# One engine or two for the rounding of the FP4 layers in a six-layer kernel on eight cores

## The chip, the cores and the metric

The kernel runs on the 8 cores of one Trainium2 chip. Each core works on one row of the batch (512 tokens of 128 numbers) with all the weights, and the cores exchange nothing. The metric is the device time in microseconds (us) of the slowest core. The engines are named as the profile names them: PE is the matrix engine (TensorE), DVE is VectorE, ACT is ScalarE, POOL is GpSimd, SP starts transfers.

## The reference

Six residual layers run one after the other, each behind a layer norm without weights: a half-step MLP, an attention with latent keys, the same MLP, an FP4 feed-forward layer, a second attention, and the same FP4 layer again.

```python
x = x + 0.5 * L0_ffn(layernorm(x));  x = x + L0_attn(layernorm(x))
x = x + 0.5 * L0_ffn(layernorm(x));  x = x + 0.5 * L1_ffn(layernorm(x))
x = x + L1_attn(layernorm(x));       x = x + 0.5 * L1_ffn(layernorm(x))

def fp4_quant_dequant(x):            # blocks of 16 along the last dimension
    scale = max(max(|xb|) / 6, 1e-12)
    xn = xb / scale
    return nearest_of([0, .5, 1, 1.5, 2, 3, 4, 6], |xn|) * sign(xn) * scale

def _L1_ffn_ref(x, w_gate, w_up, w_down):     # 128 -> 352 -> 128
    gate = fp4_linear(x, w_gate);  y = fp4_linear(x, w_up)   # both sides quantised
    return fp4_linear(silu(gate) * y, w_down)
```

## The kernel before

The 512 tokens of a core are four tiles of 128 tokens (partitions). Each layer is worked on in two halves, a = 0 and 1, of two tiles each (`HT` = 2). Every engine has its own program, written out by hand, and the engines meet only at semaphores; nothing but these programs sets the order. The layers are numbered 0 to 5, and the FP4 layers are 3 and 5.

An FP4 layer quantises four pieces of work, called units. Unit 0 and unit 1 are the normalised input of half 0 and half 1: two tiles of 128 numbers in each partition, so 2 x 8 = 16 blocks. Unit 2 and unit 3 are the product silu(gate) * up of half 0 and half 1: two tiles of 352 numbers, 2 x 22 = 44 blocks. The text calls them x0, x1, h0 and h1.

`fp4_quantise` is what DVE does for a unit. First come six steps for the scale: the largest magnitude of each block (L1006), the scale (L1010), its inverse (L1014), the division (L1017, called `xn`), the exponent of each number (L1023) and the constant for the rounding made from it (L1028, called `mg`). Each of the six is one instruction for each tile, tile 0 then tile 1, and each waits only for the instruction two before it. Then comes the rounding: add `mg`, subtract `mg`, multiply by the scale. Before the change the rounding is split by blocks. POOL takes the first `POOL_BLOCKS` = 8, 12, 30 and 14 blocks of the four units in `fp4_round` (L1074, L1076, L1078), DVE the rest, as one instruction for each of the three steps (L1034, L1036, L1038), each waiting for the one before it. Semaphore `pq` counts POOL's steps, `dr` DVE's finished roundings and `dq` DVE's steps.

PE turns the rounded numbers (`fp4_turn` L243 for x0 and x1, `fp4_turn_product` L964 for h0 and h1, six transposes each for the latter), multiplies them by the gate and up weights (L951) or by the down weights (L974). The function `rounded` holds the waits ahead of each tile's transposes. ACT copies turned tiles from the accumulators to SBUF (L249, L992, L993) and makes silu (L984). DVE makes the product (`fp4_product`, L1056) and the residual (`fp4_residual`, L1065). `warm` (L189) is a run of matmuls whose result nobody reads, put where PE would otherwise have nothing to do.

The order on DVE in an FP4 layer is: norm and x0, the residual of the layer before for half 1 (L300 in layer 3, L823 in layer 5), norm and x1, product and h0, product and h1, residual of half 0, residual of half 1; in layer 3 the norm of layer 4 follows each residual.

Of the kernel before, what the change touches and what calls it, by code (L numbers as in the profile page):

```python
# [16 lines left out]
P = 128  # L17
# [10 lines left out]
FI = 352  # L28
# [99 lines left out]
class Fp4Sems(LayerSems):  # L128
    def __init__(self, sem, i):
        LayerSems.__init__(self, sem, i)  # L130
        self.pq = sem(f"l{i}_pq")
        self.dq = sem(f"l{i}_dq")
        self.dr = sem(f"l{i}_dr")
        self.gu = sem(f"l{i}_gu")
        self.sg = sem(f"l{i}_sg")
        self.hm = sem(f"l{i}_hm")
        self.ht = sem(f"l{i}_ht")
        self.hT = sem(f"l{i}_hT")
        self.dn = sem(f"l{i}_dn")
# [760 lines left out]
def unit_x(a):  # L900
    return a
# [5 lines left out]

UNIT_BLOCKS = (HT * D // BLK,) * 2 + (HT * FI // BLK,) * 2  # L910
POOL_BLOCKS = (8, 12, 30, 14)
SCALE_STEPS = 12


def on_vector(unit):
    return POOL_BLOCKS[unit] < UNIT_BLOCKS[unit]


def steps_before(unit):

    return sum(SCALE_STEPS + 2 * on_vector(u) for u in range(unit))


def roundings(unit):

    return sum(on_vector(u) for u in range(unit + 1))


def rounded(pe, s, unit):

    def tile(n):
        if n == 0 or POOL_BLOCKS[unit] > UNIT_BLOCKS[unit] // HT:
            pe.wait_ge(s.pq, 3 * unit + 3)
        if POOL_BLOCKS[unit] < (n + 1) * UNIT_BLOCKS[unit] // HT:
            pe.wait_ge(s.dr, roundings(unit))
    return tile


# [58 lines left out]
def fp4_quantise(dve, s, unit, ready, src, xn, q, out):  # L997


    nb = src.shape[1] // HT  # L1000
    tiles = tuple(enumerate((slice(0, nb), slice(nb, 2 * nb))))
    n = steps_before(unit)
    for h, i in tiles:
        if ready is not None:
            ready(h)
        dve.tensor_reduce(q.scale[:, i], src[:, i, :], AX, ALU.max, apply_absolute_value=True)\  # L1006
           .then_inc(s.dq, 1)
    for h, i in tiles:
        dve.wait_ge(s.dq, n + (h + 1))
        dve.tensor_scalar(q.scale[:, i], q.scale[:, i], 1.0 / 6.0, 1e-12, ALU.mult, ALU.max)\  # L1010
           .then_inc(s.dq, 1)
    for h, i in tiles:
        dve.wait_ge(s.dq, n + (h + 3))
        dve.reciprocal(q.inv[:, i], q.scale[:, i]).then_inc(s.dq, 1)  # L1014
    for h, i in tiles:
        dve.wait_ge(s.dq, n + (h + 5))
        dve.tensor_tensor(xn[:, i, :], src[:, i, :],  # L1017
                          q.inv[:, i].unsqueeze(2).to_broadcast([P, nb, BLK]), ALU.mult)\
           .then_inc(s.dq, 1)
    for h, i in tiles:  # L1020

        dve.wait_ge(s.dq, n + (h + 7))
        dve.tensor_scalar(q.mg[:, i, :].bitcast(U32), xn[:, i, :].bitcast(U32), 0x7F800000, None,  # L1023
                          ALU.bitwise_and).then_inc(s.dq, 1)
    for h, i in tiles:

        dve.wait_ge(s.dq, n + (h + 9))
        dve.tensor_scalar(q.mg[:, i, :], q.mg[:, i, :], 1.0, MAGIC, ALU.max, ALU.mult)\  # L1028
           .then_inc(s.dq, 1)
    if not on_vector(unit):  # L1030
        return
    i = slice(POOL_BLOCKS[unit], 2 * nb)
    dve.wait_ge(s.dq, n + 12)
    dve.tensor_tensor(xn[:, i, :], xn[:, i, :], q.mg[:, i, :], ALU.add).then_inc(s.dq, 1)  # L1034
    dve.wait_ge(s.dq, n + 13)
    dve.tensor_tensor(xn[:, i, :], xn[:, i, :], q.mg[:, i, :], ALU.subtract).then_inc(s.dq, 1)  # L1036
    dve.wait_ge(s.dq, n + 14)
    dve.tensor_tensor(out[:, i, :], xn[:, i, :],  # L1038
                      q.scale[:, i].unsqueeze(2).to_broadcast([P, i.stop - i.start, BLK]), ALU.mult)\
       .then_inc(s.dr, 1)  # L1040


def blocks(rows):
    return rows.rearrange("p t (n c) -> p (t n) c", c=BLK)
# [17 lines left out]
def fp4_residual(dve, k, s, a):  # L1062
# [1 line left out]
    xs = k.x[:, half_of(a), :].rearrange("p t d -> p (t d)")  # L1064
    dve.scalar_tensor_tensor(xs, k.bank[7 - a][:, 0:HT * P], 0.5, xs, ALU.mult, ALU.add)\  # L1065
       .then_inc(s.res, 1)


def fp4_round(pool, s, unit, xn, q, out):

    n, i = 3 * unit, slice(0, POOL_BLOCKS[unit])

    pool.wait_ge(s.dq, steps_before(unit) + SCALE_STEPS - (i.stop <= UNIT_BLOCKS[unit] // HT))
    pool.tensor_tensor(xn[:, i, :], xn[:, i, :], q.mg[:, i, :], ALU.add).then_inc(s.pq, 1)  # L1074
    pool.wait_ge(s.pq, n + 1)
    pool.tensor_tensor(xn[:, i, :], xn[:, i, :], q.mg[:, i, :], ALU.subtract).then_inc(s.pq, 1)  # L1076
    pool.wait_ge(s.pq, n + 2)
    pool.tensor_tensor(out[:, i, :], xn[:, i, :],  # L1078
                       q.scale[:, i].unsqueeze(2).to_broadcast([P, i.stop, BLK]), ALU.mult)\
        .then_inc(s.pq, 1)  # L1080


def fp4_round_x(pool, k, s, a):
    fp4_round(pool, s, unit_x(a), k.xn[a], k.xquant[a], blocks(k.xq[:, half_of(a), :]))


def fp4_round_h(pool, k, s, a):
    h = blocks(k.h[:, a, :, :])
    fp4_round(pool, s, unit_h(a), h, k.hquant[a], h)


def build(nc, a):
    ctx = ExitStack()
    with ctx:
# [156 lines left out]
        @block.gpsimd  # L1251
        def _(pool):
            pool.memset(k.half_neg[:, :], -0.5)
            pool.memset(k.ident[:, :], 0.0).then_inc(by_pool, 1)
            pool.wait_ge(by_pool, 1)
            pool.affine_select(out=k.ident[:, :], in_=k.ident[:, :], compare_op=ALU.not_equal, fill=1.0,
                               base=0, pattern=[[-1, P]], channel_multiplier=1).then_inc(made, 1)
            pool.memset(w4, 0.0).then_inc(zeroed, 1)
            pool.memset(k.ident_b[:, :], 0.0)
            pool.memset(k.mask[:, :], 0.0)  # L1260
            pool.memset(hm4[:, :, :], 1.0).then_inc(zeroed, 1)
            pool.wait_ge(zeroed, 2)
            pool.affine_select(out=k.ident_b[:, :], in_=k.ident_b[:, :], compare_op=ALU.not_equal,
                               fill=1.0, base=0, pattern=[[-1, P]], channel_multiplier=1)\
                .then_inc(picked, 1)
            for h in HALVES:
                ln_rstd(pool, k, S[0], h)
            pool.affine_select(out=k.mask[:, :], in_=k.mask[:, :], compare_op=ALU.is_ge,
                               fill=NEG, base=0, pattern=[[-1, P]], channel_multiplier=1)\
                .then_inc(picked, 1)  # L1270
            pool.wait_ge(ld_b2, 16)
            pool.tensor_scalar(k.b2[:, :], k.b2[:, :], 0.5, 1.0, ALU.mult, ALU.mult)\
                .then_inc(by_pool, 1)
            pool.wait_ge(by_pool, 2)
            for h in HALVES:
                mlp_bias(pool, k, S[0], h)
            for h in HALVES:
                ln_rstd(pool, k, S[1], h)

            pool.memset(k.v5[:, :, :, :], 0.0)  # L1280
            pool.affine_select(out=hm4[:, :, :], in_=hm4[:, :, :], compare_op=ALU.is_ge, fill=0.0, base=0,
                               pattern=[[-32, 4], [-HD2, G]], channel_multiplier=1)\
                .then_inc(by_pool, 1)
            pool.wait_ge(by_pool, 3)
            pool.affine_select(out=hm4[:, :, :], in_=hm4[:, :, :], compare_op=ALU.is_ge, fill=0.0,
                               base=HD2 - 1, pattern=[[32, 4], [HD2, G]], channel_multiplier=-1)\
                .then_inc(by_pool, 1)

            def round_weights():

                pool.wait_ge(w_scaled, 1)
                pool.tensor_tensor(wn, wn, wmg, ALU.add).then_inc(w4q, 1)
                pool.wait_ge(w4q, 1)
                pool.tensor_tensor(wn, wn, wmg, ALU.subtract).then_inc(w4q, 1)
                pool.wait_ge(w4q, 2)
                pool.tensor_tensor(v, w_n, wscale.unsqueeze(2).to_broadcast(on_blocks), ALU.mult)\
                    .then_inc(w4q, 1)

            round_weights()
            for h in HALVES:  # L1300
                ln_rstd(pool, k, S[2], h)
                mlp_bias(pool, k, S[2], h)
            for h in HALVES:
                ln_rstd(pool, k, S[3], h)
                fp4_round_x(pool, k, S[3], h)
            for h in HALVES:
                fp4_round_h(pool, k, S[3], h)
            for h in HALVES:
                ln_rstd(pool, k, S[4], h)
            att_gpsimd(pool, k, S[4])  # L1310
            for h in HALVES:
                ln_rstd(pool, k, S[5], h)
                fp4_round_x(pool, k, S[5], h)
            for h in HALVES:
                fp4_round_h(pool, k, S[5], h)

        @block.scalar
        def _(act):
# [256 lines left out]
```

## Time and profile before

| | us |
|---|---|
| median of 3 runs | 237.29 |
| lowest and highest | 235.46, 237.51 |
| the profiled execution's own time | 237.14 |
| its span on core 7, the slowest | 235.0 |
| spans of the eight cores | 231.1 to 235.0 |

The profiled execution's time is that of its slowest core with what lies around the span, 2.14 us here. All the rows below are of this execution, and of core 7 where nothing else is said. Over the whole span PE is busy 82% of the time, DVE 68%, ACT 51% and POOL 28%; layer 3 fills the stretch from about 104 to 134 us, layer 5 from about 202 us to the end.

### The profile page before, as it was taken

How to read it: one execution, taken by the hardware profiler on the slowest of the kernel's cores; microseconds unless marked ns; L12 is line 12 of the kernel's file. 1: busy time of each engine (PE TensorE's matmuls, PEld its weight loads, DVE VectorE, ACT ScalarE, POOL GpSimd, SP SyncE). 2: the span in 40 equal slices, each digit the busy share in tenths (PEclk: the TensorE clock that was granted, in tenths of full speed). 3: DMA queues.
4: the chain of work that ended last, by engine and by line, in shares of the span. 5: the costliest groups of instructions: out<-in, count | busy, mean ns of one | idle time of the engine just before them, and what ended most of it. 6: DMA issues, size and time to landing. Idle time of an engine off the chain costs nothing.

```text
span 235.0 us, 4661 instructions; the slowest of 8 cores (231.1 to 235.0 us)
## 1 busy us (share of the span) xinstructions
PE 192.1 (82%) x1757; PEld 152.9 (65%) x1757; DVE 160.5 (68%) x386; ACT 120.7 (51%) x380; POOL 65.9 (28%) x89
## 2 busy tenths in 40 slices
PE   0796998997897987889776888888888889896964
PEld 0595466675676776678565767766766666874754
DVE  2228678967879652638999532687787955789980
ACT  2243349994979752156211434789696966120211
POOL 3514065000000000323264112794223240132640
PEclk9998699999999999999999799589999999998895
DMA  4664399990000000000000006400000000000001
GB/s 96 169 122 81 68 148 132 133 213 17 3 3 0 4 0 3 0 3 1 0 0 3 0 5 162 103 3 1 3 0 3 1 3 3 0 0 3 0 0 45
DMA packets 8597, 9.01 MB, mean 38 GB/s; under 512 B 1728, under 2 KB 5888, under 8 KB 8576
## 3 DMA queue, kind: packets, MB, share of 16 engines
q1 hardware_dynamic: 7088, 7.41, 17.5%
q10 hardware_dynamic: 1488, 1.31, 2.4%
q8 instruction: 14, 0.23, 0.4%
q14 instruction: 7, 0.06, 0.1%
HBM read 3.74 MB, written 0.26 MB: 17 GB/s over the span
## 4 chain that ended last, share of the span: by engine, by line
PE 44%; DVE 27%; ACT 14%; issue 4%; DMA 4%; POOL 2%; SPq 2%; ACTq 0%; DVEq 0%
PE banks L486 13%; ACT probs L626 9%; PE banks L514 8%; PE banks L458 6%; PE banks L265 3%; DVE arena L1036 3%; DVE arena L1038 3%; DVE nrm L227 3%; PE banks L974 2%; POOL rstd L220 2%; ACT arena L636 2%; DVE arena L1006 2%; PE banks L467 2%; DVE arena L1017 2%; DVE arena L1034 2%
## 5 line engine op out<-in xcount | busy, mean ns | idle before, releaser
L626 ACT ACTIVATE probs<-banks,nmax 128x256 f32<-128x256 f32 (+3 forms) x128 | 65.9, 535 | 6.2 <-DVE nmax L732 3.9
L486 PE MATMUL banks<-ident,probs 128*128 128x128 f32 x304 | 50.0, 286 | 12.4 <-ACT probs L626 10.6
L486 PEld LDWEIGHTS banks<-ident,probs 128*128 128x128 f32 x304 | 34.6, 146 | 18.1 <-ACT probs L626 15.1
L220 POOL TENSOR_TENSOR rstd<-ve,half_neg 128x2 f32<-128x2 f32 x12 | 8.4, 700 | 89.6 <-DVE ve L213 89.6
L189 PEld LDWEIGHTS banks<-ident 128*128 128x128 f32 x250 | 29.4, 193 | 1.2 <-issue 0.4
L189 PE MATMUL banks<-ident 128*128 128x128 f32 x250 | 30.0, 275 | 0.0
L626 ACT ACTIVATION_READ_ACCUMULATOR probs<-banks,nmax 128x1 f32 x128 | 27.5, 215 | 0.0
L636 ACT ACTIVATE arena<-banks 128x512 f32<-128x512 f32 x24 | 14.3, 598 | 19.6 <-PE banks L486 19.2
L735 DVE TENSOR_REDUCE nmax<-banks 128x2 f32<-128x768 f32 x16 | 15.3, 954 | 12.4 <-PE banks L467 12.3
L458 PE MATMUL banks<-stack,qpair 96*128 96x128 f32 (+2 forms) x64 | 21.0, 398 | 2.2 <-ACT probs L626 1.3
L738 DVE TENSOR_REDUCE nmax<-banks 128x2 f32<-128x1024 f32 x16 | 19.4, 1215 | 4.4 <-PE banks L467 4.4
L467 PE MATMUL banks<-mask,ident_b 128*128 128x256 bf16 (+1 forms) x80 | 21.6, 270 | 0.0
L749 DVE COPY arena<-banks 128x512 f32<-128x512 f32 x27 | 18.2, 678 | 4.5 <-PE banks L486 4.3
L249 ACT ACTIVATE nT<-banks 128x256 f32<-128x256 f32 x12 | 4.7, 388 | 31.6 <-PE banks L243 31.5
L458 PE MATMUL banks<-kst,stack 96*128 96x128 f32 (+2 forms) x64 | 20.3, 383 | 0.6 <-DMA stack<-qpair 0.4
L846 POOL TENSOR_TENSOR arena<-arena,decay 128x512 f32<-128x512 f32 x11 | 13.9, 1274 | 23.4 <-ACT arena L636 23.4
L751 DVE TENSOR_TENSOR arena<-banks,decay 128x512 f32<-128x512 f32 (+1 forms) x29 | 17.5, 605 | 1.9 <-PE banks L486 1.6
L732 DVE TENSOR_REDUCE nmax<-banks 128x2 f32<-128x512 f32 x16 | 10.9, 683 | 5.2 <-PE banks L467 5.2
L227 DVE TENSOR_SCALAR nrm<-x,mv,rstd 128x128 f32<-128x128 f32 x24 | 8.5, 456 | 8.7 <-POOL rstd L220 8.6
L458 PEld LDWEIGHTS banks<-stack,qpair 96*128 96x128 f32 x64 | 11.1, 204 | 4.4 <-ACT probs L626 2.1
L467 PEld LDWEIGHTS banks<-mask,ident_b 128*128 128x128 bf16 x80 | 8.0, 100 | 9.1 <-issue 4.9
L951 PE MATMUL banks<-wgu,nT 128*128 128x352 f32 x32 | 12.2, 533 | 1.9 <-ACT nT L249 1.9
(133 smaller groups left out, 326.4 us busy)
## 6 DMA issues: line engine op xcount, KB each, us to landing
stack<-qpair SPq DMA_DIRECT2D x9, 256.0 KB, 7.0
stack<-qpair SPq DMA_DIRECT2D x6, 128.0 KB, 3.4
decay<-in_decay SPq DMA_DIRECT2D x1, 640.0 KB
kst<-split SPq DMA_DIRECT2D x3, 192.0 KB, 3.3
qpair<-split SPq DMA_DIRECT2D x3, 192.0 KB, 3.9
w<-in_L_ffn_W SPq DMA_DIRECT2D x2, 256.0 KB, 5.4
probs<-in_L_attn_Wq ACTq DMA_DIRECT2D x1, 512.0 KB, 5.2
probs<-in_L_attn_Wout ACTq DMA_DIRECT2D x2, 256.0 KB, 6.1
```

Of the source, the lines that this page charges most:

```text
L189: pe.matmul(k.bank[bank][:, 0:P], k.ident[:, :], k.ident[:, :], start=True, stop=True)
L227: last = dve.tensor_scalar(k.nrm[:, t, :], k.x[:, t, :], k.mv[:, t, 0:1], k.rstd[:, t:t + 1], ALU.subtract, ALU.mult)
L458: pe.matmul(out[:, c:c + w], queries(g, j, i), keys(g, j, w), start=(h, i, c) == pieces[0], stop=False)
L467: pe.matmul(diagonal, k.ident_b[:, :], mask, start=False, stop=True).then_inc(s.nat, 1)
L486: last = pe.transpose(out[:, n * P:(n + 1) * P], k.probs[:, g % 2, 2 * (pair % 2) + h, b * P:(b + 1) * P], k.ident[:, :])
L514: last = pe.matmul(out[h * 32:(h + 1) * 32, i * P:(i + 1) * P], val, k.turned[:, g % 2, h, c:c + P], start=first, stop=final)
L626: last = act.activation(k.probs[:, g % 2, head, at:at + w], src[:, c:c + w], ACT.Exp, bias=k.nmax[:, g % 2, i, head:head + 1], accum_out=k ...
L636: act.activation(turn_places(k.turned[:, g % 2], pair % 2, v, latent), turn_source(k.bank[TURNS[m % 2]], v, latent), ACT.Copy).then_inc(s. ...
L735: dve.tensor_reduce(own[:, 2, :], k.banks[:, 1:3, P:4 * P], AX, ALU.max, negate=True)
L738: last = dve.tensor_reduce(own[:, 3, :], k.banks[:, 3:5, :], AX, ALU.max, negate=True)
L749: dve.tensor_copy(out, src).then_inc(s.by_dve, 1)
L751: dve.tensor_tensor(out, src, decay_places(k, v), ALU.mult).then_inc(s.by_dve, 1)
```

## The change

POOL does no rounding any more: `fp4_round`, `fp4_round_x`, `fp4_round_h`, the semaphore `pq` and the numbers `POOL_BLOCKS` are gone. DVE rounds all blocks of each unit, in the manner of the six steps ahead: each of the three steps is one instruction for each tile, and each waits for the instruction two before it. `dr` now counts tiles, and PE waits ahead of each tile's transposes for that tile alone.

```diff
 def rounded(pe, s, unit):
     def tile(n):
-        if n == 0 or POOL_BLOCKS[unit] > UNIT_BLOCKS[unit] // HT:
-            pe.wait_ge(s.pq, 3 * unit + 3)
-        if POOL_BLOCKS[unit] < (n + 1) * UNIT_BLOCKS[unit] // HT:
-            pe.wait_ge(s.dr, roundings(unit))
+        pe.wait_ge(s.dr, HT * unit + n + 1)
     return tile
...
-    if not on_vector(unit):
-        return
-    i = slice(POOL_BLOCKS[unit], 2 * nb)
-    dve.wait_ge(s.dq, n + 12)
-    dve.tensor_tensor(xn[:, i, :], xn[:, i, :], q.mg[:, i, :], ALU.add).then_inc(s.dq, 1)
-    dve.wait_ge(s.dq, n + 13)
-    dve.tensor_tensor(xn[:, i, :], xn[:, i, :], q.mg[:, i, :], ALU.subtract).then_inc(s.dq, 1)
-    dve.wait_ge(s.dq, n + 14)
-    dve.tensor_tensor(out[:, i, :], xn[:, i, :],
-                      q.scale[:, i].unsqueeze(2).to_broadcast([P, i.stop - i.start, BLK]), ALU.mult)\
-       .then_inc(s.dr, 1)
+    for h, i in tiles:
+        dve.wait_ge(s.dq, n + (h + 11))
+        dve.tensor_tensor(xn[:, i, :], xn[:, i, :], q.mg[:, i, :], ALU.add).then_inc(s.dq, 1)
+    for h, i in tiles:
+        dve.wait_ge(s.dq, n + (h + 13))
+        dve.tensor_tensor(xn[:, i, :], xn[:, i, :], q.mg[:, i, :], ALU.subtract).then_inc(s.dq, 1)
+    for h, i in tiles:
+        dve.wait_ge(s.dq, n + (h + 15))
+        dve.tensor_tensor(out[:, i, :], xn[:, i, :],
+                          q.scale[:, i].unsqueeze(2).to_broadcast([P, nb, BLK]), ALU.mult)\
+           .then_inc(s.dr, 1)
...
             for h in HALVES:
                 ln_rstd(pool, k, S[3], h)
-                fp4_round_x(pool, k, S[3], h)
-            for h in HALVES:
-                fp4_round_h(pool, k, S[3], h)
```

On DVE, unit h0 of layer 3 and the product of half 1 behind it stand like this before the change (224 of the 704 numbers of a partition are DVE's):

```order
L1028 TENSOR_SCALAR arena<-arena 128x352 [waits l3_dq] x2
L1034 TENSOR_TENSOR arena<-arena 128x224 [waits l3_dq]
L1036 TENSOR_TENSOR arena<-arena 128x224 [waits l3_dq]
L1038 TENSOR_TENSOR arena<-arena 128x224 [waits l3_dq]
L1056 TENSOR_TENSOR arena<-arena,banks 128x352 [waits l3_sg] x2
```

And like this after it:

```order
L1008 TENSOR_SCALAR arena<-arena 128x352 [waits l3_dq] x2
L1012 TENSOR_TENSOR arena<-arena 128x352 [waits l3_dq] x2
L1015 TENSOR_TENSOR arena<-arena 128x352 [waits l3_dq] x2
L1018 TENSOR_TENSOR arena<-arena 128x352 [waits l3_dq] x2
L1036 TENSOR_TENSOR arena<-arena,banks 128x352 [waits l3_sg] x2
```

Three instructions of 224 numbers became six of 352. On PE, the transposes of h1 in layer 3 with the warm matmuls ahead and the down product behind them stand like this before:

```order
L189 MATMUL banks<-ident 128x128 [waits l3_sg]
L189 MATMUL banks<-ident 128x128 x5
L964 MATMUL banks<-ident,arena 128x128 [waits l3_dr,l3_pq,l3_hT]
L964 MATMUL banks<-ident,arena 128x128
L964 MATMUL banks<-ident,arena 96x128
L964 MATMUL banks<-ident,arena 128x128 [waits l3_dr]
L964 MATMUL banks<-ident,arena 128x128
L964 MATMUL banks<-ident,arena 96x128
L974 MATMUL banks<-wdn,arena 128x128 [waits l3_hT]
```

After the change the order of PE's instructions is the same, and the waits of tile 0 differ:

```order
L944 MATMUL banks<-ident,arena 128x128 [waits l3_dr,l3_hT]
L944 MATMUL banks<-ident,arena 128x128
L944 MATMUL banks<-ident,arena 96x128
L944 MATMUL banks<-ident,arena 128x128 [waits l3_dr]
L944 MATMUL banks<-ident,arena 128x128
L944 MATMUL banks<-ident,arena 96x128
```

The wait for `pq` is gone, and `dr` reaches the awaited count once for each tile instead of once for both.

## Rows read from the trace of the kernel before

**Rows 1.** Span and mean granted clock: the slowest core, its die, another core.

```profile
core 1: 231.1 us, clock 0.978
...
core 7: 235.0 us, clock 0.944
...
die 1 (median of its cores): 233.3 us, clock 0.954
```

**Rows 2.** Timeline, DVE, unit h0 of layer 3: start, duration, instruction, count.

```profile
117.62 0.93 DVE L1017 TENSOR_TENSOR arena<-arena 128x352 f32<-128x352 f32 x2
118.47 0.59 DVE L1023 TENSOR_SCALAR arena<-arena 128x352 uint32<-128x352 uint32 x2
118.97 0.59 DVE L1028 TENSOR_SCALAR arena<-arena 128x352 f32<-128x352 f32 x2
119.60 0.39 DVE L1034 TENSOR_TENSOR arena<-arena 128x224 f32<-128x224 f32 x1
120.02 1.27 DVE L1036 TENSOR_TENSOR arena<-arena 128x224 f32<-128x224 f32 x1
121.33 1.28 DVE L1038 TENSOR_TENSOR arena<-arena 128x224 f32<-128x224 f32 x1
122.53 0.94 DVE L1056 TENSOR_TENSOR arena<-arena,banks 128x352 f32<-128x352 f32 x2
```

**Rows 3.** Timeline, POOL, the same unit.

```profile
119.64 1.41 POOL L1074 TENSOR_TENSOR arena<-arena 128x480 f32<-128x480 f32 x1 [3.70 <-DVE arena L1028]
121.13 1.24 POOL L1076 TENSOR_TENSOR arena<-arena 128x480 f32<-128x480 f32 x1
122.44 1.03 POOL L1078 TENSOR_TENSOR arena<-arena 128x480 f32<-128x480 f32 x1
```

**Rows 4.** L1017 by shape: durations in ns, least, median, largest.

```profile
L1017 DVE TENSOR_TENSOR arena<-nrm,arena x8: 281/283/285, 106.7 to 211.4; 128x128 f32<-128x128 f32 x8
L1017 DVE TENSOR_TENSOR arena<-arena x8: 493/506/519, 117.6 to 223.5; 128x352 f32<-128x352 f32 x8
```

**Rows 5.** Timeline, DVE, unit x0 of layer 3.

```profile
106.73 0.48 DVE L1017 TENSOR_TENSOR arena<-nrm,arena 128x128 f32<-128x128 f32 x2
107.12 0.36 DVE L1023 TENSOR_SCALAR arena<-arena 128x128 uint32<-128x128 uint32 x2
107.40 0.35 DVE L1028 TENSOR_SCALAR arena<-arena 128x128 f32<-128x128 f32 x2
...
109.23 0.41 DVE L300 SCALAR_TENSOR_TENSOR x<-banks,x 128x256 f32<-128x256 f32 x1
```

**Rows 6.** Timeline, DVE, unit x1 of layer 3.

```profile
113.62 0.35 DVE L1028 TENSOR_SCALAR arena<-arena 128x128 f32<-128x128 f32 x2
...
115.35 0.94 DVE L1056 TENSOR_TENSOR arena<-arena,banks 128x352 f32<-128x352 f32 x2
```

**Rows 7.** Timeline, DVE, unit h1 of layer 3.

```profile
126.15 0.59 DVE L1028 TENSOR_SCALAR arena<-arena 128x352 f32<-128x352 f32 x2
126.78 1.00 DVE L1034 TENSOR_TENSOR arena<-arena 128x480 f32<-128x480 f32 x1
...
128.84 0.91 DVE L1038 TENSOR_TENSOR arena<-arena 128x480 f32<-128x480 f32 x1
```

**Rows 8.** Timeline, PE, layer 3 from h0's transposes; in brackets the wait.

```profile
123.52 0.88 PE L964 MATMUL banks<-ident,arena 128*128 128x128 f32 x6 [1.31 <-POOL arena L1078]
...
126.15 1.50 PE L189 MATMUL banks<-ident 128*128 128x128 f32 x12
129.89 1.01 PE L964 MATMUL banks<-ident,arena 128*128 128x128 f32 x6 [2.24 <-DVE arena L1038]
131.10 2.90 PE L974 MATMUL banks<-wdn,arena 128*128 128x128 f32 x12 [0.20 <-ACT arena L993]
```

**Rows 9.** Timeline, DVE, unit h1 of layer 5.

```profile
224.44 0.59 DVE L1028 TENSOR_SCALAR arena<-arena 128x352 f32<-128x352 f32 x2
...
227.12 0.90 DVE L1038 TENSOR_TENSOR arena<-arena 128x480 f32<-128x480 f32 x1
```

**Rows 10.** Timeline, ACT, the second silu of half 0 in layer 3.

```profile
113.71 0.46 ACT L984 ACTIVATE arena<-banks 128x352 f32<-128x352 f32 x1 [0.72 <-PE banks L951]
```

**Rows 11.** Timeline, PE, h1 of layer 3 on core 1, and on core 0.

```profile
129.50 1.51 PE L964 MATMUL banks<-ident,arena 128*128 128x128 f32 x6 [2.24 <-DVE arena L1038]
```

```profile
130.53 1.60 PE L974 MATMUL banks<-wdn,arena 128*128 128x128 f32 x12 [0.37 <-ACT arena L993]
```

More of the change, by code:

```diff
@@ L130, in __init__ @@
         LayerSems.__init__(self, sem, i)
-        self.pq = sem(f"l{i}_pq")
         self.dq = sem(f"l{i}_dq")
@@ L905, in unit_h @@
     return 2 + a
[L910 to L926, printed above, removed]
+STEPS = 16
 def rounded(pe, s, unit):
     def tile(n):
-        if n == 0 or POOL_BLOCKS[unit] > UNIT_BLOCKS[unit] // HT:
-            pe.wait_ge(s.pq, 3 * unit + 3)
-        if POOL_BLOCKS[unit] < (n + 1) * UNIT_BLOCKS[unit] // HT:
-            pe.wait_ge(s.dr, roundings(unit))
+        pe.wait_ge(s.dr, HT * unit + n + 1)
     return tile
@@ L1001, in fp4_quantise @@
     tiles = tuple(enumerate((slice(0, nb), slice(nb, 2 * nb))))
-    n = steps_before(unit)
+    n = STEPS * unit
     for h, i in tiles:
@@ L1066, in fp4_residual @@
        .then_inc(s.res, 1)
[L1069 to L1089, printed above, removed]
 def build(nc, a):
@@ L1312, in _ @@
                 ln_rstd(pool, k, S[5], h)
-                fp4_round_x(pool, k, S[5], h)
-            for h in HALVES:
-                fp4_round_h(pool, k, S[5], h)
         @block.scalar
```

## The prediction

> **What bounds the kernel now.** I read the cores first [rows 1]. Core 7 sets the time: its span is 235.0 us, its die's median 233.3 us, so nearly 2 us of the metric belong to that core alone, and they go with the clock (0.944 against 0.978 on the quickest core). Then I followed the chain of waits through layer 3 on the timeline. From x0's scale to the end of h1's rounding DVE never pauses except for the norm of half 1: each unit's last rounding step is followed at once by the next DVE instruction (L1056 at 122.53, right behind L1038 from 121.33) [rows 2]. PE is what waits: 1.31 us ahead of h0's transposes and 2.24 us ahead of h1's [rows 8]. After h1's rounding the end is PE's: six transposes, ACT's copies, twelve down matmuls (2.90 us), then DVE's residual. So in an FP4 layer the path is DVE's row of instructions, then PE's tail, and a microsecond taken out of DVE's rounding is a microsecond of the layer. Layer 5 repeats this: its h1 has the same instructions at the same spacings within 0.03 us [rows 9].
>
> **How the split works on the chip.** The reader should lay DVE's and POOL's rows of h0 side by side [rows 2, 3]. DVE's L1034 (224 numbers) starts at 119.60, just ahead of POOL, and takes 0.39 us. L1036 and L1038, of the same form and size, take 1.27 and 1.28 us. POOL's L1074 ends at 121.05 (119.64 + 1.41), L1036 at 121.29, 0.24 us later; POOL's L1076 ends at 122.37 and L1038 at 122.61, again 0.24 us later. The slow ones thus end as if DVE had begun when POOL was done. What a number costs DVE alone comes from L1017, which has the same operation, two SBUF inputs, and no POOL instruction beside it: 283 ns for 128 numbers, 506 ns for 352 [rows 4], so 1.0 ns for each number and 0.155 us fixed. For 224 numbers this makes 0.38 us, which is the undisturbed L1034's 0.39 us [rows 2]. It also makes 0.22 us of streaming, which is the 0.24 us that L1036 needs after POOL's end. The two engines take turns, and POOL's share of the rounding is DVE waiting time.
>
> The Trainium skill says the same in "SBUF — State Buffer", section "Who interferes with whom": a DVE instruction with two SBUF inputs and a GpSimd instruction that reads SBUF exclude each other, and the loser blocks fully. The rule that speaks against the change is the Trainium skill's too, in "Perfetto Trace Analysis", section "Optimizing Scalar/DVE Operations": every further DVE instruction costs some 60 ns on SBUF, so larger operations are better. The change adds 3 x 8 = 24 instructions, and by that page they would be an estimated 24 x 0.06 = 1.4 us. The trace agrees with that price, since pairs have it inside their spacing, used next.
>
> **The change part by part.** The new instructions are pairs, as the six steps ahead are, each waiting for the instruction two before it. So I take the spacing of such pairs. For 352 numbers, L1017 starts at 117.62 and L1023 at 118.47, so a pair of two-input instructions takes 0.85 us [rows 2]. For 128 numbers it is 107.12 - 106.73 = 0.39 us, taken as 0.40 [rows 5]. The fixed part of a 128-wide instruction in a pair is then 0.20 - 0.13 = 0.07 us, already counted. The pair L1028 ahead ends its slot 0.28 us (128) or 0.50 us (352) after its start, as the step from L1023 to L1028 shows [rows 2, 5].
>
> x0: the first rounding can start at 107.40 + 0.28 = 107.68, and three pairs end their slots at 108.88; the next instruction, L300, starts at 109.23 now [rows 5]. Gain 0.35 us.
>
> x1: 113.62 + 0.28 + 1.20 = 115.10 against 115.35 for L1056 [rows 6]. Gain 0.25 us.
>
> h0: 118.97 + 0.50 + 3 x 0.85 = 122.02 against 122.53 [rows 2]. Gain 0.51 us.
>
> h1: what counts is when PE may begin on tile 0. The rounding starts at 126.15 + 0.50 = 126.65. Tile 0's multiplication is the fifth of six, so it starts at 126.65 + 2 x 0.85 = 128.35 and ends 0.51 us later at 128.86. Now PE waits for the end of L1038, 128.84 + 0.91 = 129.75 [rows 7]. Gain 0.89 us, of which 0.43 us is the signal for each tile. Tile 1 follows 0.43 us behind tile 0, and three transposes take at least 0.44 us (0.88 us for six) [rows 8], so tile 1 is ready as PE comes to it.
>
> Layer 3 gains 0.35 + 0.25 + 0.51 + 0.89 = 2.00 us. For layer 5 the last term is 227.12 + 0.90 = 228.02 against 224.44 + 0.50 + 1.70 + 0.51 = 227.15, so 0.87 us [rows 9], and the rest I take as in layer 3. Together 3.98 us, 4.0.
>
> **What could eat it on the way.** DVE comes to the product of half 0 earlier by 0.35 + 0.25 = 0.60 us, at 114.75, where silu's second tile is ready at 113.71 + 0.46 = 114.17 and is wanted only 0.43 us after that [rows 6, 10]; cover is left. The gate and up matmuls of x0 do not move, as PE spends its time in warm matmuls until then, so that cover does not grow. Those of x1 wait for x1's rounding, which comes earlier, and for the product of half 0, which comes earlier too, so h1's product is covered at least as well. In POOL's queue nothing stood behind the roundings but the powers of the norms (L220), which never had to wait for them; their removal costs and gives nothing. No transfer is moved. The residual of half 1 waits for PE's tail, which moves by the whole gain, and that of half 0 with the next norm is done in its shade.
>
> **The clock.** This is what I can't read off. The down matmuls of h1 took 2.90 us on core 7 and 1.60 us on core 0 [rows 8, 11], after the same 2.24 us without PE work: the granted clock was at its lower level (1.2 GHz) on one and at 2.4 GHz on the other. The change moves the gap. h0's transposes start when DVE's tile 0 is done, at 118.97 + 0.50 + 1.70 + 0.51 - 0.60 = 121.08 instead of 123.52, 2.4 us earlier, and the warm matmuls behind them move with them; h1's start 2.0 us earlier. The gap of 2.24 us so becomes about 2.6 us, and the one of 1.31 us nearly goes. Core 7 already pays the lower level in this tail, so I leave this at nothing for the sum. The bounds: both tails back at the higher level give 2 x (2.90 - 1.60) = 2.6 us more; transposes that fall to the lower level too, as on core 1 (1.51 us against 0.88 us) [rows 8, 11], cost 2 x 0.63 = 1.3 us. On the warm matmuls behind layer 3's tail the loss can be 1.50 us for each 12, so at most some 2 us again for the two dozen that stand there.
>
> **The rivals.** First, the clock eats part of it: transposes in both tails and the warm matmuls behind at the lower level, 1.3 + 1.5 = 2.8 us at most, most likely half. That gives 233.2 + 1.4 = 234.6, at worst 236.0. For it speaks the longer gap ahead of h1; against it that DVE's layer gets shorter with the same PE work, so PE idles less in all.
>
> Second, the clock gives: on all cores one of the two tails stays at the higher level, 233.2 - 1.3 = 231.9. Cores 0 and 1 show that either is possible after the same gap [rows 1, 11].
>
> Third, the signal for each tile gives nothing, because PE, ACT or the wait of tile 1 sets the tail: 2 x 0.43 us are lost, 234.1. Against it speaks that tile 1's transposes take as long as DVE's lag.
>
> Fourth, the slower side: the long instructions are DVE's own cost for reading two full-sized inputs, not POOL's doing. L1034 of h1 takes 1.00 us for 480 numbers, 2.1 ns each [rows 7]. One layer rounds 3 x (512 + 1408) = 5760 numbers, by that 12.1 us, where DVE now spends 1.55 + 1.45 + 3.06 + 3.10 = 9.16 us. That is 2.9 us more, less 352 x 2.1 ns = 0.7 us by tile 0's head start: 2.2 us for a layer, 4.4 for both, 241.5 us. It decides from 9.16 / 5760 = 1.6 ns for a number. Against it speak the 0.39 us of L1034 (1.7 ns with all its fixed part) [rows 2] and the two fits of 0.24 us. The Trainium skill, "Perfetto Trace Analysis", section "Optimizing Scalar/DVE Operations", also says that offloading some work to GpSimd may make sense where DVE is saturated, and that by the shared port it might not help; this rival is its first half.
>
> **How the numbers follow.** The profiled execution took 237.14 us, 0.15 us below the median of 237.29, so its sum stands for the median: 237.14 - 3.98 = 233.2 us, 1.7% less. The forecast has 0.60 (its own range 232.3 to 234.0), the clock that eats 0.14, the clock that gives 0.13, the idle signal 0.09, the slower side 0.04. The range from 231.4 to 235.6 holds all but the last, the far end of the first rival and the case of both tails at the higher level (230.6). Faster by over 1% means below 234.92, and about 1% is what a measurement of this kernel can tell from no change: the forecast, the giving clock, the idle signal and half of the eating clock make 0.87, and I keep 0.86; within 1% is 0.10; slower 0.04.
>
> **What would show it.** In the profile of the changed kernel the rounding instructions should take about 0.28 us (128 numbers) and 0.51 us (352), pairs of them 0.40 and 0.85 us. From the start of L1028's pair to the next other DVE instruction it should be 1.48 us for x0 and x1 and 3.05 us for h0 (now 1.83, 1.73 and 3.56). PE's transposes of h1 should begin about 0.14 us after tile 0's multiplication, while tile 1's still runs, and h0's should not wait for long. Layer 5 from the start of its norm to the residual should be 2.0 us shorter. I am wrong if a 352-wide rounding takes well over 0.51 us with POOL silent, or if the lower clock level turns up in places where it was not: L951 or the transposes.

## The result and the profile after

| | before | changed |
|---|---|---|
| median, us | 237.38 (4 runs) | 233.91 (4 runs) |
| lowest and highest | 235.46, 237.51 | 232.52, 234.92 |
| ratio, 95% interval | | 0.9864 [0.9826, 0.9902] |
| profiled execution: time, slowest span | 237.14, 235.0 (core 7) | 234.92, 233.2 (core 0) |

The changed kernel is 1.4% faster, 3.5 us by the medians; forecast were 233.2 us and 1.7%. Of the four runs of the changed kernel one was disturbed, and the ratio leaves it out. Lines of the code have new numbers: L1003 and L1008 are what L1023 and L1028 were, L1012, L1015, L1018 the three rounding steps, L1036 the product, L944 and L954 the transposes and the down product of h0 and h1, L931 the gate and up product.

DVE's timeline of x0's end and of h0 in layer 3 answers to [rows 2, 5] (core 0; start, duration, instruction, count):

```profile
109.08 0.36 DVE L1008 TENSOR_SCALAR arena<-arena 128x128 f32<-128x128 f32 x2
109.35 0.49 DVE L1012 TENSOR_TENSOR arena<-arena 128x128 f32<-128x128 f32 x2
109.75 0.49 DVE L1015 TENSOR_TENSOR arena<-arena 128x128 f32<-128x128 f32 x2
110.16 0.49 DVE L1018 TENSOR_TENSOR arena<-arena 128x128 f32<-128x128 f32 x2
110.56 0.42 DVE L299 SCALAR_TENSOR_TENSOR x<-banks,x 128x256 f32<-128x256 f32 x1
...
120.06 0.59 DVE L1008 TENSOR_SCALAR arena<-arena 128x352 f32<-128x352 f32 x2
120.56 0.95 DVE L1012 TENSOR_TENSOR arena<-arena 128x352 f32<-128x352 f32 x2
121.43 0.95 DVE L1015 TENSOR_TENSOR arena<-arena 128x352 f32<-128x352 f32 x2
122.30 0.95 DVE L1018 TENSOR_TENSOR arena<-arena 128x352 f32<-128x352 f32 x2
123.17 0.95 DVE L1036 TENSOR_TENSOR arena<-arena,banks 128x352 f32<-128x352 f32 x2
```

The reader should take the differences of starts: 0.40 and 0.41 us for a pair of 128-wide steps, 0.87 us for a pair of 352-wide ones. From L1008 to the next other instruction it is 1.48 us for x0 (1.83 before) and 3.11 us for h0 (3.56 before). By form, the last step's instructions take:

```profile
L1018 DVE TENSOR_TENSOR arena<-arena x16: 280/402/520, 110.2 to 225.7; 128x128 f32<-128x128 f32 x8, 128x352 f32<-128x352 f32 x8
```

PE's timeline of layers 3 and 5 on the same core answers to [rows 8]:

```profile
122.88 0.98 PE L944 MATMUL banks<-ident,arena 128*128 128x128 f32 x6
...
125.50 1.50 PE L188 MATMUL banks<-ident 128*128 128x128 f32 x12
129.71 1.33 PE L944 MATMUL banks<-ident,arena 128*128 128x128 f32 x6 [2.71 <-DVE arena L1018]
131.09 2.66 PE L954 MATMUL banks<-wdn,arena 128*128 128x128 f32 x12
...
213.75 2.60 PE L931 MATMUL banks<-wgu,nT 128*128 128x352 f32 x8 [0.62 <-DVE arena L1036]
...
225.94 1.51 PE L944 MATMUL banks<-ident,arena 128*128 128x128 f32 x6 [2.71 <-DVE arena L1018]
227.51 2.93 PE L954 MATMUL banks<-wdn,arena 128*128 128x128 f32 x12
```

h0's transposes no longer wait; h1's wait 2.71 us where it was 2.24. On this core the lower clock level (1.2 GHz) has reached h1's transposes in both layers: 1.33 and 1.51 us against 0.88 at 2.4 GHz.

**Layer by layer, on all cores.** The slowest core mixes several things, so I measured on each core's timeline the stretch from the first norm statistics of layer 3 (L201, now L200) to the start of its last residual (L1065, now L1045), and the same for layer 5. On core 7 of the kernel before these are 103.46 to 134.04 us and 201.76 to 232.35. The third stretch lies between the two, the attention; the first column is when layer 3 starts.

| kernel | layer 3 starts | layer 3 | attention | layer 5 |
|---|---|---|---|---|
| before | 101.0 to 103.6 | 29.28 to 30.62 | 65.6 to 67.8 | 29.28 to 30.62 |
| changed | 101.0 to 105.2 | 27.51 to 29.09 | 65.9 to 67.8 | 27.41 to 29.09 |

The least values are those of cores whose PE ran the tails at the higher level, and they come back within 0.02 us from core to core, so they compare like with like: layer 3 lost 1.77 us, layer 5 lost 1.87 us, 3.64 us together. The larger values of these two columns are those of cores on which a tail ran at the lower level. What the first and third column vary by is scatter that the change doesn't explain. The slowest core of the changed kernel's profile started layer 3 at 105.15 us, 1.7 us later than the slowest core before. Its first residual came at 16.71 us instead of 15.33, when nothing of the change had run yet.

### The profile page after: what moved, and what is told of

Same layout as the page of the kernel before. It is cut to its first block, busy times and chain, and to the rows that moved or that the text cites. A ratio compares the mean times of both kernels' runs of the same rounds, so it can differ in the third digit from the quotient of the medians.

```text
span 233.2 us, 4657 instructions; the slowest of 8 cores (227.7 to 233.2 us)
## 1 busy us (share of the span) xinstructions
PE 193.1 (83%) x1757; PEld 154.0 (66%) x1757; DVE 158.6 (68%) x410; ACT 120.8 (52%) x380; POOL 47.3 (20%) x65
## 4 chain that ended last, share of the span: by engine, by line
PE 46%; DVE 25%; ACT 14%; issue 6%; DMA 4%; POOL 2%; SPq 2%; POOLq 0%; ACTq 0%; DVEq 0%
PE banks L485 13%; ACT probs L625 8%; PE banks L513 8%; PE banks L457 6%; PE banks L264 4%; PE banks L954 2%; DVE nrm L226 2%; PE banks L466 2%; ACT arena L635 2%; POOL rstd L219 2%; DVE arena L986 2%; PE banks L528 2%; DVE arena L1015 2%; DVE arena L1012 2%; DVE arena L997 2%
## 5 line engine op out<-in xcount | busy, mean ns | idle before, releaser
L457 PE MATMUL banks<-kst,stack 96*128 96x128 f32 (+2 forms) x64 | 21.3, 399 | 1.4 <-DMA stack<-qpair 1.3
L457 PEld LDWEIGHTS banks<-kst,stack 96*128 96x128 f32 x64 | 10.8, 197 | 4.5 <-issue 2.2
```

The costliest lines, as they stand in the source:

```text
L457: pe.matmul(out[:, c:c + w], queries(g, j, i), keys(g, j, w), start=(h, i, c) == pieces[0], stop=False)
```

## The experiments

### The changed kernel again

No edit; four kernels shared one chip and its runs of the kernel before.

> The changed kernel once more, beside the others of this group, to have their differences on one chip. Theory (each FP4 layer is shorter by about 1.8 us at the same clock, and the lower clock level on some cores' tails scatters the slowest core by a microsecond): about 233.9 us, 232.5 to 235, ratio to the kernel before 0.983 to 0.990. Rival (part of the 1.4% was the chip's own scatter in few runs): ratio above 0.992.

Measured: 234.44 us, ratio 0.990 [0.9864, 0.9937]. Layer 3 took 27.51 to 29.10 us, layer 5 27.41 to 29.09. The gain is real and its least values are the same. The interval reaches past the rival's 0.992, so it is the layers that rule the rival out, more than the time. That the two intervals centre on 1.4 and 1.0% shows how much the slowest of eight cores scatters.

### DVE alone, but one instruction for each step

```diff
-    for h, i in tiles:
-        dve.wait_ge(s.dq, n + (h + 11))
-        dve.tensor_tensor(xn[:, i, :], xn[:, i, :], q.mg[:, i, :], ALU.add).then_inc(s.dq, 1)
+    dve.wait_ge(s.dq, n + 12)
+    dve.tensor_tensor(xn[:, :, :], xn[:, :, :], q.mg[:, :, :], ALU.add).then_inc(s.dq, 1)
...
-        pe.wait_ge(s.dr, HT * unit + n + 1)
+        pe.wait_ge(s.dr, unit + 1)
```

> The changed kernel with DVE alone, but with one instruction for each rounding step over both tiles and one signal for each unit, as DVE did its share before. It separates the removal of GpSimd's share from the pairs and the signal for each tile. Theory: an x unit's three steps take 3 x (256 x 1.0 ns + 0.155 us + 0.03) = 1.32 us against 1.21 in pairs, an h unit's 3 x (0.704 + 0.155 + 0.03) = 2.67 us against 2.61, and the transposes of h1 start when all is done, about 0.45 us later than with the signal for each tile: 2 x (0.11 + 0.11 + 0.06 + 0.06 + 0.35) = about 1.4 us slower than the changed kernel, 235.3 us, still some 2 us faster than the kernel before. Rival (the whole gain is the signal and the pairs, and GpSimd's share cost nothing): as slow as the kernel before, 237.3 us.

Measured: 236.01 us, ratio 0.9979 [0.9958, 1.0000], 1.6 us above the changed kernel of the same group, as the theory had it (1.4), but only 0.6 us below the kernel before, where it had 2. The interval touches 1, so by the time alone the rival isn't excluded; the layers exclude it, but not by much. DVE's timeline of h0 (core 3) shows why:

```profile
118.75 0.59 DVE L1008 TENSOR_SCALAR arena<-arena 128x352 f32<-128x352 f32 x2
119.37 0.89 DVE L1011 TENSOR_TENSOR arena<-arena 128x704 f32<-128x704 f32 x1
120.30 0.89 DVE L1013 TENSOR_TENSOR arena<-arena 128x704 f32<-128x704 f32 x1
121.22 0.89 DVE L1015 TENSOR_TENSOR arena<-arena 128x704 f32<-128x704 f32 x1
122.03 0.94 DVE L1033 TENSOR_TENSOR arena<-arena,banks 128x352 f32<-128x352 f32 x2
```

A step of 704 numbers starts 0.93 us after the one before, where the pair takes 0.87, and the first starts 0.62 us behind L1008 instead of 0.50, since it must wait for both tiles. The unit needs 3.28 us; with POOL's share it needed 3.56. Up to h1's transposes layer 3 is 0.77 us shorter than before (the table further below), layer 5 likewise, which would make 1.5 us of the 2. The rest went in the tails. On the same core PE's h1 in layer 3 reads:

```profile
129.17 1.24 PE L944 MATMUL banks<-ident,arena 128*128 128x128 f32 x6 [2.88 <-DVE arena L1015]
130.46 2.75 PE L954 MATMUL banks<-wdn,arena 128*128 128x128 f32 x12
```

PE waits 2.88 us here, and h1's down matmuls took 2.27 to 2.93 us in all sixteen tails (two layers on eight cores). In the kernel before, six of the sixteen took 1.60 us, in the changed kernel four. The theory had left the clock out; that the longer wait brings the lower level everywhere fits it, but wasn't tested by itself.

### The signal for both tiles at once

```diff
-        pe.wait_ge(s.dr, HT * unit + n + 1)
+        pe.wait_ge(s.dr, HT * unit + HT)
```

> The changed kernel, but PE waits for both tiles of a unit ahead of the first transpose; DVE's program is untouched. It measures the signal for each tile alone. Theory of the prediction (0.43 us for each h1): PE's transposes of h1 start 0.43 us later, and the tails end 2 x 0.35 to 0.43 us later, so 0.7 to 0.9 us slower than the changed kernel. Rival (tile 1's transposes stall on DVE's lag, and PE's down matmuls set the end anyway): less than 0.3 us.

Measured: 233.46 us, ratio 0.9877 [0.9840, 0.9915], not above the changed kernel's 234.44; the difference drowns in the scatter. The layers show it. At the higher level layer 3 takes 27.85 us (three cores) against 27.51, layer 5 27.84 against 27.41. The signal for each tile is worth 0.34 + 0.43 = 0.77 us where the clock is equal, as the theory had it (0.7 to 0.9).

### What the three parts are worth

With the last two kernels the gain can be divided, on any core and whatever its clock, up to the point where PE begins h1's transposes. Layer 3, from the first L201 or L200 to the first transpose:

| kernel, core | statistics start | transposes start | us |
|---|---|---|---|
| before, core 7 | 103.46 | 129.89 | 26.43 |
| DVE alone, one instruction for each step, core 1 | 103.55 | 129.21 | 25.66 |
| pairs, signal for both, core 3 | 104.14 | 129.13 | 24.99 |
| changed, core 5 | 103.77 | 128.33 | 24.56 |

Taking GpSimd's share away gives 0.77 us, the pairs 0.67 us, the signal 0.43 us, 1.87 us in all.

### GpSimd writes, but reads nothing

```diff
-    pool.tensor_tensor(xn[:, i, :], xn[:, i, :], q.mg[:, i, :], ALU.add).then_inc(s.pq, 1)
+    pool.memset(SCRATCH[s.layer == 5][:, 0:w], 1.0).then_inc(s.pq, 1)
...
```

> The kernel before, with GpSimd's three rounding instructions of each unit replaced by memsets of the same number of values into a buffer of its own, which only write; DVE's instructions are unchanged. GpSimd's share of the numbers stays unrounded, so part of the computation is left out. Theory (a GpSimd instruction that reads SBUF and a DVE instruction with two SBUF inputs exclude each other): DVE's 224-wide steps beside GpSimd fall from 1.27 us to 0.39 us, the 480-wide ones from 1.0 to 0.64, the 128-wide ones from 0.50 to 0.28. Rival (DVE's long steps are its own, or any GpSimd instruction blocks it): they stay at 1.27, 1.0 and 0.50 us.

Measured: 228.79 us, ratio 0.9647 [0.9595, 0.9699]. DVE's h0 in layer 3 (core 0), the same instructions as in [rows 2], and GpSimd's beside them:

```profile
120.30 0.39 DVE L1035 TENSOR_TENSOR arena<-arena 128x224 f32<-128x224 f32 x1
120.73 0.39 DVE L1037 TENSOR_TENSOR arena<-arena 128x224 f32<-128x224 f32 x1
121.15 0.39 DVE L1039 TENSOR_TENSOR arena<-arena 128x224 f32<-128x224 f32 x1
```

```profile
120.32 0.50 POOL L1075 MEMSET scr<- 128x480 f32 x1 [4.02 <-DVE arena L1029]
120.88 0.50 POOL L1077 MEMSET scr<- 128x480 f32 x1
121.43 0.50 POOL L1079 MEMSET scr<- 128x480 f32 x1
```

L1037 and L1039 were L1036 and L1038, and fell from 1.27 and 1.28 us to 0.39, with GpSimd busy beside them. The 480-wide steps fell from 1.00 to 0.66 us, the 128-wide ones from 0.51 to 0.29. So it isn't GpSimd's being busy that held DVE, but something that its rounding does and a memset doesn't: it reads SBUF, and it computes. No run here separates these two. The FP4 layers take 25.33 us each here at the higher level.

### GpSimd does its old work beside DVE, on a buffer of its own

```diff
+    pool.wait_ge(s.dq, STEPS * unit + 12 - (POOL_BLOCKS[unit] <= UNIT_BLOCKS[unit] // HT))
+    pool.tensor_tensor(a, a, b, ALU.add).then_inc(s.pq, 1)
+    pool.wait_ge(s.pq, n + 1)
+    pool.tensor_tensor(a, a, b, ALU.subtract).then_inc(s.pq, 1)
...
```

> The changed kernel, and GpSimd does its old three instructions of each unit as well, with the old sizes and at the old places, but on a buffer of its own that nobody reads; nobody waits for it. Theory (the engines exclude each other): DVE's rounding pairs wait for each GpSimd instruction, an h0 unit for three of 1.0 us and more; the gain is lost and the kernel is slower than the one before, since DVE now also has all the numbers: up to 2 x 3072 ns of GpSimd's own streaming and starts, 3 to 6 us above the changed kernel. Rival (no exclusion, GpSimd costs DVE nothing): DVE's rounding instructions stay at 0.28 and 0.51 us and the time at 233.9 us.

GpSimd's three instructions read two full-sized inputs here, where the third used to read the small scale. Measured: 243.08 us, ratio 1.0248 [1.0204, 1.0291]. The rival falls; the price is more than the theory's 3 to 6 us, 8 to 9 above the changed kernel. Layer 3 takes 31.98 or 31.99 us on five cores and 33.38 on cores 1 and 3, with the tail at the lower level, where the changed kernel takes 29.09: 2.9 to 4.3 us in this layer. The two timelines (core 3, layer 3, h0 and h1) show who blocks whom:

```profile
119.76 0.96 DVE L1016 TENSOR_TENSOR arena<-arena 128x352 f32<-128x352 f32 x2
120.63 0.96 DVE L1019 TENSOR_TENSOR arena<-arena 128x352 f32<-128x352 f32 x2
121.50 0.96 DVE L1022 TENSOR_TENSOR arena<-arena 128x352 f32<-128x352 f32 x2
122.37 0.95 DVE L1040 TENSOR_TENSOR arena<-arena,banks 128x352 f32<-128x352 f32 x2
125.22 1.67 DVE L1001 TENSOR_TENSOR arena<-arena 128x352 f32<-128x352 f32 x2
...
129.16 1.87 DVE L1019 TENSOR_TENSOR arena<-arena 128x352 f32<-128x352 f32 x2
```

```profile
119.99 3.53 POOL L1059 TENSOR_TENSOR scr<-scr 128x480 f32<-128x480 f32 x1 [3.83 <-DVE arena L1012]
123.60 1.20 POOL L1061 TENSOR_TENSOR scr<-scr 128x480 f32<-128x480 f32 x1
124.88 1.20 POOL L1063 TENSOR_TENSOR scr<-scr 128x480 f32<-128x480 f32 x1
```

In h0 DVE's six rounding instructions keep their pace, and GpSimd's first one is shut out until they are over: L1022's pair ends at 122.46, L1059 at 123.52, 1.06 us later, close to the 1.03 us that L1078 took beside instructions with one SBUF input [rows 3]. This happened in h0 of both layers on all cores, and in 9 of the 16 h1 units (a 224-wide add took 3.24 us there, 1.05 in the other seven). In x0 and x1 it didn't: GpSimd's adds took 0.57 and 0.71 us and DVE's pairs up to 0.75 and 0.89 instead of 0.49. So the engines block each other in both directions; what decides which one loses, the runs don't show. GpSimd's backlog then meets h1, where a pair of divisions (L1001) takes 1.67 us instead of 0.93. The theory had priced only GpSimd's own units, not the backlog.

### Warm matmuls in the gap ahead of h1, with the change

```diff
-WARM = dict(..., product=(12, 12), second=6,
+WARM = dict(..., product=(12, 12), second=16,
```

> The changed kernel with 16 in place of 6 warm matmul pairs between h0's down product and h1's transposes, which fills 2.4 of the 2.7 us that PE is idle there. Theory (the change lengthened this gap from 2.24 to 2.71 us and the clock falls to its lower level in it or behind it on more cores): h1's transposes take 0.9 us and its down matmuls 1.6 us on all cores in both FP4 layers, where some cores now show 1.5 and 2.9; the slowest core gains 1.3 to 2.5 us, about 232 us. Rival (the clock falls for what was done before the gap, or falls elsewhere instead): no gain, 233.9 us, or slower where the warm matmuls themselves run at the lower level and delay the transposes.

Each of the 6 or 16 shows as two records in the trace (6 as x12), hence pairs. Measured: 231.09 us, ratio 0.9780 [0.9735, 0.9825]. All eight cores look alike (core 0 here, PE, the tails of both layers):

```profile
129.30 0.89 PE L944 MATMUL banks<-ident,arena 128*128 128x128 f32 x6 [0.47 <-DVE arena L1018]
130.51 1.60 PE L954 MATMUL banks<-wdn,arena 128*128 128x128 f32 x12 [0.32 <-ACT arena L973]
...
223.14 0.89 PE L944 MATMUL banks<-ident,arena 128*128 128x128 f32 x6 [0.47 <-DVE arena L1018]
224.36 1.60 PE L954 MATMUL banks<-wdn,arena 128*128 128x128 f32 x12 [0.33 <-ACT arena L973]
```

This is 3.4 us below the changed kernel of the same group, more than the 1.3 to 2.5 us of the theory. Layer 3 takes 27.50 to 27.52 us and layer 5 27.40 to 27.41 us on every core. The cores' granted clock:

```profile
core 0: 228.8 us, clock 0.983
core 1: 226.5 us, clock 0.977
core 2: 229.0 us, clock 0.985
```

### The same in the kernel before

```diff
-second=6
+second=14
```

> The kernel before with 14 in place of 6 warm matmul pairs ahead of h1's transposes, filling 1.9 of its 2.24 us gap. Control for the same edit on the changed kernel. Theory (the gap ahead of h1 lets the clock fall): the down matmuls of h1 take 1.6 us on all cores, and the slowest core gains 1.3 to 2.6 us, about 235.3 us. Rival (the clock falls for another reason): about 237.4 us.

Measured: 235.24 us, ratio 0.9936 [0.9911, 0.9961], the time that the theory gave. But its reason holds in part only. h1's down matmuls do take 1.60 us everywhere, while on most cores the lower level now shows in h0's, which stand between the two gaps (core 0, layer 3):

```profile
122.42 0.87 PE L964 MATMUL banks<-ident,arena 128*128 128x128 f32 x6 [1.31 <-POOL arena L1078]
123.60 2.39 PE L974 MATMUL banks<-wdn,arena 128*128 128x128 f32 x12 [0.31 <-ACT arena L993]
129.80 0.82 PE L964 MATMUL banks<-ident,arena 128*128 128x128 f32 x6
```

The longer row of warm matmuls, run partly at that level (28 of them in 4.18 us on core 0, in 3.29 on core 3, whose h0 was at the higher level), then ends late and holds h1's transposes up: layer 3 took about 30.27 us on five cores and 29.29 on three. With the change there is no gap ahead of h0, and this doesn't happen.

### Both gaps of the kernel before filled, beside the changed kernel with 16

```diff
-product=(12, 12), second=6
+product=(17, 17), second=14
```

> The kernel before with both of PE's gaps in the FP4 layers filled: 14 in place of 6 warm matmul pairs ahead of h1's transposes and 17 in place of 12 ahead of h0's, where 1.31 us were idle. It asks how much of the time of the changed kernel with 16 warm pairs (0.978 of the kernel before) is the clock's and could be had without the change. Theory (clock and rounding are separate terms): at the higher level in all tails each FP4 layer takes 29.28 us on every core, against 27.51 and 27.41 with the change, so this kernel stays 3.6 us behind the changed kernel with 16 pairs, about 234.7 us, ratio 0.992. Rival (the gain of the warm pairs needs only the clock): within 1.5 us of the changed kernel with 16 pairs.

> The changed kernel with 16 warm pairs ahead of h1's transposes once more, on the same chip as the kernel before with its gaps filled. Theory: ratio 0.974 to 0.982 as in the first group, 27.5 and 27.4 us for the two FP4 layers on all cores. Rival (the first group caught a lucky phase of the clock): some cores show h1's down matmuls at 2.9 us, ratio above 0.985.

Measured: the kernel before with both gaps filled 236.40 us, ratio 0.9967 [0.9939, 0.9996]; the changed kernel with 16 warm pairs 230.92 us, ratio 0.9764 [0.9735, 0.9793]. In the first, layer 3 takes 29.28 to 29.30 us on all cores and layer 5 29.28 or 29.29 on six of eight (up to 29.94); in the second, 27.50 to 27.54 and 27.40 to 27.43. So the clock was made equal in the FP4 layers, and the change is worth 1.78 + 1.87 = 3.65 us there, as without the warm matmuls. The rival, that the clock alone would do, falls. The times differ by 5.5 us, 1.8 more than the layers explain and than the theory forecast (234.7 us for the first). In the profiles the start of layer 3 and the attention scatter in both kernels (101.6 to 105.4 us and 65.6 to 68.9 us); the slowest core of the first had 68.91 us of attention. What sets the level there I didn't try to find, so this part stays open.

## Why the prediction held

**What bounds the kernel: right up to h1's transposes.** Every microsecond taken out of DVE's rounding came back there, since DVE has no pause; behind them 0.10 us was lost in layer 3 (see the tail). One reading beside it was wrong: that core 7's extra time goes with its clock. Core 6 had the lower clock (0.943) and a span of 231.3 us; it had started layer 3 at 101.00 us, core 7 at 103.46.

**The two engines take turns: right, and shown.** The kernel whose GpSimd only writes has DVE's steps at 0.39 us, as worked out from L1017's durations; the kernel whose GpSimd reads a buffer that nobody shares has DVE blocked again. By the Trainium skill, "SBUF — State Buffer", section "Who interferes with whom", a DVE instruction with two SBUF inputs contends with a GpSimd instruction that reads SBUF and not with one that only writes; the trace agrees, with 0.39 against 1.27 us.

**The four gains: three a little too large.** x0 took 1.48 us from L1008 as forecast. h0 came to 3.11 us instead of 3.05, because a pair of rounding steps takes 0.87 us and not the 0.85 of L1017's pair. Three pairs make 0.06 us for a unit. Why they are slower stays open: the small scale as second input isn't it, since L1018 has it too and takes 518 ns, as L1012 does (519) with two full-sized inputs, while L997 (once L1017) takes 507. PE began h1's transposes 2.91 us after L1008 (126.80 to 129.71 on core 0), forecast 2.71 + 0.14 = 2.85. Up to there layer 3 gained 1.87 us, where 2.00 were forecast.

**The tail of layer 3: a term put at nothing.** I wrote that tile 1 would be ready as PE comes to it, and that the residual of half 0 with the next norm is done in the shade of PE's tail. The first held: the down matmuls start 1.21 us after the first transpose, as before. The second did not. From the first transpose to the residual it took 2.95 us on core 5, where it was 2.85 before on core 0. Core 5 of the changed kernel, layer 3:

```profile
129.54 1.60 PE L954 MATMUL banks<-wdn,arena 128*128 128x128 f32 x12 [0.32 <-ACT arena L973]
130.77 0.60 DVE L226 TENSOR_SCALAR nrm<-x,mv,rstd 128x128 f32<-128x128 f32 x2 [0.80 <-POOL rstd L219]
131.28 0.42 DVE L1045 SCALAR_TENSOR_TENSOR x<-banks,x 128x256 f32<-128x256 f32 x1
```

And core 0 of the kernel before:

```profile
131.33 0.60 DVE L227 TENSOR_SCALAR nrm<-x,mv,rstd 128x128 f32<-128x128 f32 x2 [0.82 <-POOL rstd L220]
132.17 0.42 DVE L1065 SCALAR_TENSOR_TENSOR x<-banks,x 128x256 f32<-128x256 f32 x1 [0.24 <-PE banks L974]
```

Before, DVE was done with the next layer's norm and waited 0.24 us for PE. Now PE's matmuls end at 131.14, and the residual follows straight behind the norm, without a wait: the signal lets PE start 0.43 us sooner, but DVE's norm doesn't come sooner by it. So 0.10 of the 0.43 us went back in layer 3. Layer 5 has no next norm, and there the same stretch took 2.86 us before and after (core 1). At equal clock 3.64 us came of 3.98.

**What the gain consists of: right in sum, told too simply.** I called GpSimd's share waiting time, and readers may take from this that removing it is the gain. It alone gave 0.77 us of 1.87 in layer 3, since DVE then has to do the work itself; the pairs and the signal made the other 1.10 us. The kernel with GpSimd's share removed and nothing else was only just faster than the one before (0.9979), also because all its tails ran at the lower level. The per-unit terms held this in their differences, but no term named it.

**The clock: put at nothing, and a little was lost.** The gap grew to 2.71 us (2.6 forecast). The lower level reached h1's transposes on more cores than before, 1.51 us as core 1 had shown [rows 11], which the prediction had named as a sign of being wrong; its first rival is partly true. The first rival priced this at 1.3 us; on the profiled slowest core it is 0.45 us in layer 3 and 0.63 in layer 5. The medians differ by 3.47 us and the layers at equal clock by 3.64, less than the scatter between runs, so the median gives the clock no price. The mean over the eight cores does: the two layers together fell from 60.19 to 56.79 us, 3.40 us, some 0.2 less than at equal clock. That L951 of layer 5 would no longer fall to the lower level was not forecast: 2.60 us on core 0 now. On six of eight cores it took over 4 us before, outside the path.

**The chances.** The four named for faster by over 1% add up to 0.60 + 0.13 + 0.09 + 0.07 = 0.89, not to the 0.87 that was written.

**The slower side: shown false.** With GpSimd silent the three steps of h0 take 3 x 0.87 = 2.61 us, 1.2 ns a number with all fixed parts. The rival needed 3 x 704 x 2.1 ns = 4.4 us and decided from 1.6 ns. The offloading that the Trainium skill holds possible where DVE is saturated, in "Perfetto Trace Analysis", section "Optimizing Scalar/DVE Operations", costs more than it gives here. The same page's caution about the shared port is what the trace shows.

## What to carry to other kernels

Where an engine on the path shares its work with another, compare the duration of one instruction with and without the other beside it before counting the share as parallel: here DVE steps of 224 numbers took 1.3 us with GpSimd rounding beside them and 0.39 without. When work is brought back to the busy engine, give it as interleaved pieces with a signal for each, which here was worth more than taking the other engine away (1.10 against 0.77 us up to h1's transposes in layer 3). And after a change that moves PE's gaps, fill them again: the same kernel with 10 more warm matmul pairs in a gap that had moved went from 0.990 to 0.978 of the time before.

## What the runs showed of the hardware that I had not expected

GpSimd can lose against a whole row of closely packed DVE instructions, and not only against one: its 480-wide add in h0 lasted 3.53 us, until DVE's six instructions were over, where its next two took 1.20 us each. It isn't always so: in x0 and x1 the two alternated. A 704-wide two-input instruction on DVE takes 0.89 us and a 352-wide one 0.52, so about 1.05 ns a number, an estimate from these two. By that a dependent step of 704 numbers, 0.93 us from start to start, costs about 0.2 us above its streaming of 0.74 us, while each instruction of an interleaved pair costs 0.435 us for 352, some 0.07 us above it. And the level of PE's clock ahead of a gap's end is not a matter of that gap alone: filling h1's gap in the kernel before moved the lower level to h0's down product (2.39 us instead of 1.60), and in the changed kernel all sixteen tails ran at the higher level once the gap ahead of h1 was cut to 0.47 us, with none ahead of h0.
